# Attention scores as three products of fp32r parts in a fused attention and expert kernel

### What does this kernel compute?

```python
q = (lat @ Wq).reshape(b, n, HEADS, DHEAD).transpose(0, 2, 1, 3)
k, v = np.split(ctx @ Wkv, 2, axis=-1)                # then by heads, as q
k = apply_rope(k, cos, sin)        # [x1*cos - x2*sin, x2*cos + x1*sin]
attn = einsum('bhnd,bhsd->bhns', q, k) * scale
attn = softmax(clip(attn, -11.0, 11.0))
x = x + (einsum('bhns,bhsd->bhnd', attn, v) -> [n, INNER]) @ Wo + bo
# then: top-2 of 8 experts by logits, gelu(h @ w1 + b1) @ w2 + b2, weighted, added to x
```

### What does the change do?

Queries and rotated keys are kept as a rounded part (fp32r, by ScalarE) and a remainder (by VectorE), and the scores are three fp32r products of these; unit 0 keeps whole f32 queries and keys. For the room this takes, the exponentials have three half-unit buffers where they had four, the raw weights lie elsewhere, and the matrix that spreads the last reciprocals is loaded and copied in the last unit. In eight units the queries are projected before the values. Clips, scalings and the remainders come in a new order on VectorE, and the first routing is decided in the last unit. Cut to its core:

```diff
-REST = 9
+REST = 8
-W_HI_UNIT = (6, 7, 9, 10)
+W_HI_UNIT = (3, 7, 9, 10)
+QUERIES_FIRST = (3, 5, 7, 8, 9, 10, 11, 12)
-        e_buf = sb("e_buf", [P, 2, 2 * GH * 2 * NQ])
-        k_rot = sb("k_rot", [P, 2, 2, NK])
+        e_buf = sb("e_buf", [P, 3, GH * 2 * NQ])
+        k_hi = sb("k_hi", [P, 2, 2, NK])
+        k_lo = sb("k_lo", [P, 2, 2, NK])
-        q_sb = sb("q_sb", [P, 2, 2, NQ])
+        q_hi = sb("q_hi", [P, 2, 2, NQ])
+        q_lo = sb("q_lo", [P, 2, 2, NQ])
 # TensorE, scores
-                    for half in range(2):
+                    terms = [(k_first[:, half, :], q_whole[:, half, :]) for half in range(2)]
+                    if n:
+                        terms = [(kp[:, n % 2, half, :].bitcast(F32R), qp[:, n % 2, half, :].bitcast(F32R))
+                                 for half in range(2) for kp, qp in ((k_hi, q_hi), (k_hi, q_lo), (k_lo, q_hi))]
+                    for i, (kp, qp) in enumerate(terms):
                         for h in range(GH):
                             rows = slice(32 * h, 32 * h + 32)
                             ins = mm(bank(h)[:, (kt % 2) * NQ:(kt % 2 + 1) * NQ],
-                                     k_rot[rows, n % 2, half, kt * P:(kt + 1) * P], q_sb[rows, n % 2, half, :],
-                                     start=(half == 0), stop=(half == 1))
+                                     kp[rows, kt * P:(kt + 1) * P], qp[rows, :],
+                                     start=(i == 0), stop=(i == len(terms) - 1))
 # TensorE, weigh
-                pe.wait_ge(q_done, min(n + 3, UNITS))
+                pe.wait_ge(q_done, min(n + 2, UNITS - 1))
 # TensorE, slot
+                if n in QUERIES_FIRST:
+                    queries(n + 2)
                 if n + 1 < UNITS:
                     values(n + 1, 0)
                     values(n + 1, 1)
 # ScalarE
+                    copy(flat(q_hi[:, n % 2, :, :]).bitcast(F32R), bank(at)).then_inc(q_hi_done, 1)
+            def keys_hi(n):
+                after(act, scores_done, 2 * n - 2)
+                for half in range(2):
+                    act.wait_ge(k_turned, 2 * (n - 1) + half + 1)
+                    copy(k_hi[:, n % 2, half, :].bitcast(F32R), ps[KEY_P][:, half, :]).then_inc(k_hi_done, 1)
-                if n == 1:
-                    act.wait_ge(in_rest, REST * 16)
-                    copy(flat(sel_head[:]), head_raw).then_inc(sel_done, 1)
+                if n == UNITS - 1:
+                    act.wait_ge(in_head, 16)
+                    copy(flat(sel_head), head_raw).then_inc(sel_done, 1)
 # VectorE
+            def keys_lo(n):
+                after(dve, scores_done, 2 * n - 2)
+                for half in range(2):
+                    dve.wait_ge(k_hi_done, 2 * (n - 1) + half + 1)
+                    ins = v.tensor_tensor(k_lo[:, n % 2, half, :].bitcast(F32R), ps[KEY_P][:, half, :],
+                                          k_hi[:, n % 2, half, :], ALU.subtract)
+                ins.then_inc(rope_done, 1)
+            def queries_lo(n, at=QUERY_B):
+                dve.wait_ge(q_hi_done, n)
+                v.tensor_tensor(flat(q_lo[:, n % 2, :, :]).bitcast(F32R), bank(at), flat(q_hi[:, n % 2, :, :]),
+                                ALU.subtract).then_inc(q_done, 1)
 # VectorE, slot
+                    rotate_sum(n + 1)
+                clip(n, 0, 0)
+                if more:
+                    keys_lo(n + 1)
                 clip(n, 0, 1)
                 clip(n, 1, 0)
+                if n in QUERIES_FIRST and not late:
+                    queries_lo(n + 2)
                 clip(n, 1, 1)
+                if n + 2 < UNITS and not (n in QUERIES_FIRST and not late):
+                    queries_lo(n + 2)
                 if n == UNITS - 1:
+                    route(0, "weigh")
+                    route(0, "spread")
-                if n == ROUTE_UNIT[3]:
-                    route(0, "choose")
-                    route(0, "weigh")
-                    route(0, "spread")
...
```

More of the change, by code:

```diff
@@ L112 @@
 THIRD_AT = (5, 8)
-ROUTE_AT = (9, 10, 16)
+ROUTE_AT = (10, 11, 16)
 FINISH_AT = 22
@@ L185, in build @@
         minus = sel_sum_minus[:, G * 32:]
-        sel_head = sb("sel_head", [P, PAIRS, P], F32R)
         iota = sb("iota", [P, TT, E])
@@ L202, in build @@
         comb = sb("comb", [P, TT, 2 * E])
-        w_raw = e_buf[:, 1, 0:3 * INNER].rearrange("p (i n) -> p i n", n=INNER)
-        head_raw = flat(o_sb[:, 0:4, :])
+        w_raw = [w_ffn_raw[:, 0:INNER], w_ffn_raw[:, INNER:2 * INNER], e_buf[:, 2, 0:INNER]]
+        head_raw = flat(rope_s[:])
+        sel_head = k_lo[:, 0, :, :].bitcast(F32R).rearrange("p f k -> p (f k)").rearrange("p (a n) -> p a n", n=P)
+        k_first = e_buf[:, 2, INNER:INNER + 2 * NK].rearrange("p (f k) -> p f k", f=2)
+        q_whole = e_buf[:, 1, 0:2 * NQ].rearrange("p (f q) -> p f q", f=2)
         c_rows = cT_all[:].rearrange("p a (t d) -> p (a t) d", d=D)
@@ L214, in e_at @@
         def e_at(n, r):
-            at = r * GH * 2 * NQ
-            return e_buf[:, n % 2, at:at + GH * 2 * NQ].rearrange("p (h k q) -> p h k q", k=2, q=NQ)
+            return e_buf[:, (2 * n + r) % 3, :].rearrange("p (h k q) -> p h k q", k=2, q=NQ)
         def key_order(w, odd):
@@ L244, in build @@
         b2_lo = x_parts[:, 0, 1, 0:D]
-        act_out = e_buf[:, 0, 0:BUF * CH].rearrange("p (n t) -> p n t", t=CH)
-        mid = e_buf[:, 0, BUF * CH:2 * BUF * CH].rearrange("p (n t) -> p n t", t=CH)
+        act_out = e_buf[:, (2 * UNITS - 3) % 3, :].rearrange("p (n t) -> p n t", t=CH)
+        mid = w_ffn_raw[:, 0:BUF * CH].rearrange("p (n t) -> p n t", t=CH)
         yT = rope_s[:, 0, :]
@@ L263, in build @@
         LOGITS_B = (4, 2, 2)
+        COMB_TURN_B = (2, 3, 3)
         in_ctx0 = sem("in_ctx0")
@@ L298, in build @@
         k_turned = sem("k_turned")
+        k_hi_done = sem("k_hi_done")
+        q_hi_done = sem("q_hi_done")
+        q_first = sem("q_first")
+        in_head = sem("in_head")
         rope_done = sem("rope_done")
@@ L373, in _ @@
             sp.dma_start(vec_sb[:], vecs).then_inc(in_first, 16)
-            sp.dma_start(w_raw[:, 0, :], wk).then_inc(in_qkv[0], 16)
-            sp.dma_start(w_raw[:, 1, :], wq).then_inc(in_qkv[1], 16)
+            sp.dma_start(w_raw[0], wk).then_inc(in_qkv[0], 16)
+            sp.dma_start(w_raw[1], wq).then_inc(in_qkv[1], 16)
             sp.dma_start(cos_sb[:], cos_t).then_inc(in_rope, 16)
             sp.dma_start(sin_sb[:], sin_t).then_inc(in_rope, 16)
-            sp.dma_start(w_raw[:, 2, :], wv).then_inc(in_qkv[2], 16)
+            sp.dma_start(w_raw[2], wv).then_inc(in_qkv[2], 16)
             sp.dma_start(c_rows[:, KT:, :], ctx_in[1:].rearrange("b (t p) d -> p (b t) d", p=P)).then_inc(in_more, 16)
@@ L381, in _ @@
             rest = [
-                (head_raw, consts[:, C_HEAD:C_HEAD + PAIRS * P]),
                 (sel_sum_minus[:], consts[:, C_SEL:C_HEAD]),
@@ L393, in _ @@
             assert len(rest) == REST
+            sp.wait_ge(w_lo_done, 3)
+            sp.wait_ge(rest_lo_done, 5)
             sp.dma_start(w_ffn_raw[:], w1_t).then_inc(in_up, 16)
@@ L403, in _ @@
             spread_reciprocals(2)
+            sp.wait_ge(rope_done, UNITS)
+            sp.dma_start(head_raw, consts[:, C_HEAD:C_HEAD + PAIRS * P]).then_inc(in_head, 16)
             for i, (t0, t1) in enumerate(PIECES):
@@ L487, in scores @@
                         pe.wait_ge(rope_done, n + 1)
-                    pe.wait_ge(q_done, n + 1)
+                    if n:
+                        pe.wait_ge(q_done, n)
+                    else:
+                        pe.wait_ge(q_first, 1)
                 elif n == 0:
@@ L504, in weigh @@
                 pe.wait_ge(v_done, 2 * n + 2)
-                pe.wait_ge(q_done, min(n + 3, UNITS))
+                pe.wait_ge(q_done, min(n + 2, UNITS - 1))
                 if n == ROUTE_UNIT[3]:
                     pe.wait_ge(logits_taken, 1)
-                if n == UNITS - 1:
-                    pe.wait_ge(combT_done, 1)
                 after(pe, pv_taken, n)
@@ L571, in turn_more @@
                 else:
-                    pe.wait_ge(q_done, 1)
+                    pe.wait_ge(q_first, 1)
                     if i == 2:
@@ L600, in route @@
                     for i, t in enumerate(tiles):
-                        ins = turn(to[0:2 * E, i * P:], [comb[:, t, :]])
+                        ins = turn(bank(COMB_TURN_B[r])[0:2 * E, i * P:], [comb[:, t, :]])
                     ins.then_inc(combT_filled, 1)
@@ L638, in slot @@
                 if n + 2 < UNITS:
[L639 to L644, removed]
+                    if n not in QUERIES_FIRST:
+                        if n == 0:
+                            pe.wait_ge(q_done, 1)
+                        for i in range(len(MORE)):
+                            if n == TURN_UNIT[i] and TURN_B[i] == PV_B:
+                                pe.wait_ge(affine, i + 1)
+                        if n == ROUTE_UNIT[2]:
+                            pe.wait_ge(hT_done, 1)
```

(76 more changed lines are left out.)

### What does the profiler show before the change?

One profiled execution on the slowest core, in us unless ns is written; L12 is line 12 of the kernel. 1 busy time (PEld: TensorE's weight loads), 2 busy tenths in 40 slices (PEclk: granted clock), 3 DMA queues, 4 the chain that ended last, 5 costly groups with the idle time before them and its releaser, 6 DMA issues.

```text
span 287.8 us, 6330 instructions
## 1 busy us (share of the span) xinstructions
PE 273.4 (95%) x2507; PEld 208.9 (73%) x2507; DVE 216.8 (75%) x372; ACT 164.3 (57%) x248; POOL 201.7 (70%) x153
## 2 busy tenths in 40 slices
PE   7898899999999999999999999999998996989994
PEld 6686677676876878677777967677774794868882
DVE  6899774968768697666799974999977898465543
ACT  1765976446566754456663535366453453667872
POOL 2357989879699688659688762678855475578882
PEclk9999999999999999999999999999999999899999
DMA  7990000000150000307100000600000000000101
GB/s 199 344 298 2 0 3 0 2 0 2 34 117 2 0 2 16 132 6 169 53 0 2 2 0 4 148 0 2 2 0 3 0 1 0 3 0 1 36 2 36
DMA packets 10893, 11.72 MB, mean 41 GB/s; under 512 B 1072, under 2 KB 9712, under 8 KB 10608
## 3 DMA queue, kind: packets, MB, share of 16 engines
q1 hardware_dynamic: 10592, 11.18, 13.8%
q10 hardware_dynamic: 272, 0.13, 0.2%
HBM read 10.74 MB, written 0.57 MB: 39 GB/s over the span
## 4 chain that ended last, share of the span: by engine, by line
PE 49%; POOL 22%; DVE 11%; issue 11%; ACT 3%; DMA 2%; SPq 1%; POOLq 1%; DVEq 0%; ACTq 0%
PE ps L498 13%; PE ps L517 13%; POOL w_split L1434 9%; POOL half_sum L1350 7%; PE ps L417 6%; PE ps L419 5%; PE ps L418 5%; POOL key_sum L1358 4%; PE ps L562 3%; PE ps L538 2%; DMA e_buf<-wk 2%; DVE e_buf L1050 2%; POOL rstd L1340 1%; PE ps L423 1%; DVE e_buf L1272 1%
## 5 line engine op out<-in xcount | busy, mean ns | idle before, releaser
L1350 POOL TENSOR_TENSOR half_sum<-e_buf 128x512 f32<-128x512 f32 x64 | 92.7, 1470 | 40.2 <-DVE e_buf L1050 40.0
L816 ACT ACTIVATE e_buf<-ps 128x1024 f32<-128x1024 f32 x64 | 63.6, 1026 | 55.3 <-PE ps L498 55.3
L1050 DVE TENSOR_SCALAR e_buf<-e_buf 128x1024 f32<-128x1024 f32 x64 | 62.0, 990 | 33.6 <-ACT e_buf L816 33.6
L498 PE MATMUL ps<-q_sb,k_rot 32*128 32x256 f32 x1024 | 64.5, 387 | 0.7 <-ACT q_sb L800 0.7
L498 PEld LDWEIGHTS ps<-q_sb,k_rot 32*128 32x128 f32 x1024 | 49.3, 184 | 14.5 <-issue 10.6
L517 PE MATMUL ps<-e_buf,v_sb 128*64 128x256 f32 x512 | 58.8, 382 | 0.2 <-issue 0.2
L1434 POOL TENSOR_TENSOR w_split<-e_buf,w_split 128x512 fp32r<-128x512 f32 x31 | 39.7, 1291 | 19.9 <-ACT w_split L946 19.6
L517 PEld LDWEIGHTS ps<-e_buf,v_sb 128*64 128x64 f32 x512 | 35.8, 137 | 21.3 <-issue 5.6
L1358 POOL TENSOR_TENSOR key_sum<-half_sum 128x512 f32<-128x512 f32 x30 | 42.3, 1430 | 3.2 <-PE ps L538 2.2
L1272 DVE TENSOR_TENSOR e_buf<-e_buf,ps 128x512 f32<-128x512 f32 x32 | 21.9, 686 | 16.2 <-ACT e_buf L940 12.6
L940 ACT ACTIVATE e_buf<-ps,b_sb 128x512 f32<-128x512 f32 x32 | 22.0, 688 | 9.0 <-PE ps L419 9.0
(11 more groups left out here) (142 smaller groups left out, 479.8 us busy)
## 6 DMA issues: line engine op xcount, KB each, us to landing
o_scaled<-recips SPq DMA_DIRECT2D x6, 512.0 KB, 6.1
w_ffn_raw<-w_t SPq DMA_DIRECT2D x2, 1024.0 KB, 5.3
cT_all<-ctx_in SPq DMA_DIRECT2D x1, 768.0 KB, 8.9
e_buf<-wk SPq DMA_DIRECT2D x1, 512.0 KB, 5.0
e_buf<-wq SPq DMA_DIRECT2D x1, 512.0 KB, 5.8
e_buf<-wv SPq DMA_DIRECT2D x1, 512.0 KB, 7.1
o_sb<-consts SPq DMA_DIRECT2D x1, 512.0 KB
wo_sb<-wo SPq DMA_DIRECT2D x1, 512.0 KB
```

The source lines that it names most:

```text
L498: ins = mm(bank(h)[:, (kt % 2) * NQ:(kt % 2 + 1) * NQ], k_rot[rows, n % 2, half, kt * P:(kt + 1) * P], q_sb[rows, n % 2, half, :], start=( ...
L816: nc.scalar.activation(e_at(n, r)[:, 2 * i:2 * i + 2, :, :].rearrange("p h k q -> p (h k q)"), flat(ps[i][:, :, :]), ACT.Exp, scale=SCALE) ...
L1050: v.tensor_scalar(e, e, E_MIN, E_MAX, ALU.max, ALU.min).then_inc(clip_done, 1)
L1350: ins = nc.gpsimd.tensor_tensor(half_sum[:, r, heads, :], e[:, heads, 0, :], e[:, heads, 1, :], ALU.add)
```

### What were the times without the change?

| | |
|---|---|
| median of 3 runs | 287.49 us (287.45 to 289.19) |
| profiled execution: time, span | 289.61 us, 287.8 us |
| granted TensorE clock, mean | 0.994 of full speed |
| PE, DVE, ACT, POOL busy | 273.4, 216.8, 164.3, 201.7 us |
| PE weight loads busy | 208.9 us |

### What did the forecast say?

TensorE's pace of 11.45 us a unit was to give way to VectorE's 10.86: about 0.6 us over 14 units, 8.3 us, less about 1 at the start, so 287.5 - 7 = 280.5, say 281 us, range 273 to 291.

### What happened to the run time?

Change in run time: +5.9%.

The changed kernel takes 305.12 us (median of 4, 303.71 to 305.75) against 287.66 us: ratio 1.0588, 95% interval 1.0533 to 1.0643. It is 17.5 us slower.

The account below looks back on a forecast made before the run.

Parts of the forecast that it names:

- Products in groups of four heads: Scores: twelve groups of four heads at 0.12 us, 1.44 us a half-round instead of 1.94, saving TensorE 1.0 us a unit.
- The rival that load and product are issued no faster than 61 ns a pair: Scores: 48 pairs take 2.9 us, thirty half-rounds cost 29 us more, 316 us; all slower outcomes over 1% together 0.21.
- VectorE sets the new pace: Middle units: three subtractions add 2.07 us to VectorE's 8.8 us a unit; its 10.86 us, not TensorE's 10.45, sets the pace.
- 0.6 us a unit left: Middle units: of TensorE's 1.0 us saving about 0.6 us remains under VectorE's pace, 8.3 us over 14 units.
- The rival that VectorE, nearly full, makes TensorE wait: Each unit: TensorE waits for VectorE, a smaller loss than 316 us, unpriced; all slower outcomes over 1% together 0.21.
- ScalarE has room: Middle of the kernel: ScalarE, busy 22.5 of 40 us, can take two more copies per unit.
- The start costs about 1 us: First unit: VectorE already holds up the start, so about 1 us of the gain is given back.
- the moved selection matrix and routing cancel: Start and last unit: the selection matrix copy leaving the start and the routing moved into the last unit about cancel.

### Why was the prediction wrong?

The main cause of the measured 17.5 us: making the parts puts work on VectorE and ScalarE, in their order, ahead of what TensorE waits for. Three products of the rounded parts, with no key copies and no remainders made, gave a faster kernel, 281.6 us against 287.3. With all parts made and the old order it took 307.9 us, 26 us more. Of these, ScalarE's rounded key copies cost 8.7 us by themselves (290.3 us), and VectorE's remainders another 17.6 on top. In the change's own order, leaving the remainders out brought 305.1 down to 294.5 us.

How the remainders' share divides between VectorE's time and the wait for the remainder itself is settled only in part. Subtractions on VectorE that nobody waits for cost 15.1 us by themselves (295.0 us), but at 38.7 us of VectorE where the remainders take 29.3, and with GpSimd slowed beside them; no run had exactly their load off the path. TensorE's waits for the remainder of the keys come to 10.0 us in the trace of the old order, and in that of the change to 3.2 us, all at the start: after that, by the trace, TensorE waits for what VectorE and ScalarE do later, not for the remainder itself.

- **Products in groups of four heads: right, the size too small.** The prediction took twelve groups at 0.12 us, 1.44 us a half-round of scores, 1.0 us a unit. The groups ran at 0.12 us, but the first and the last took 0.22 and 0.23, so 1.63 us against 1.94 before: 0.62 us a unit, 9.3 us of TensorE's time over thirty half-rounds. The products alone gained 5.7 us of it by the medians. The Trainium skill ("TensorE: Matmul & The Clock Gate", The mechanism) states that weight loads overlap running products only where their row groups differ. For the four heads, each in its own row group, the trace agrees: four loads and four products in 0.12 us. The "only" it does not bear out, as the projections' loads over all 128 rows ran beside products too (a load from 124.38 to 124.57 us in the trace before, a product from 124.38 to 124.66).
- **The rival that load and product are issued no faster than 61 ns a pair: did not happen.** 48 pairs took 1.63 us, 34 ns each.
- **"VectorE sets the new pace", 10.86 us a unit: this is the step that failed.** The prediction divided VectorE's busy time by the units and added 2.07 us for the remainders, as if that work could be spread over the whole time. The price was right (three remainders at 0.68 us), the pace was not. From 120 to 160 us of the changed kernel VectorE was busy for 79% only, and yet the slots from weighing to weighing took 11.0 to 19.9 us, where they took 10.2 to 16.0 before. VectorE's clips wait for exponentials that wait for scores; its rotation of the next keys comes behind them; TensorE's next values wait for that rotation. Before, the rotation in the slot of unit 3 was over at 57.3 us, when TensorE still had scores to do; after, at 60.7 us, when TensorE had none left, with the end of the rounding, a clip and the remainder still to come. Where VectorE also does statistics, scalings or the splitting of weights, TensorE waits for it: unit 3's slot lost 4.9 us and unit 11's 3.8 us (2.0 of it a wait for a scaling, with products at a granted clock of 0.79 behind it), more than half of the 12.5 us lost between the first and the last weighing.
- **The ordinary slots gave nothing back either.** The prediction had 0.6 us a unit left. With the products alone such a slot took 10.84 us (124.71 to 135.55) where it had been 11.45; in the changed kernel it took 11.55 (136.82 to 148.37). In seven slots of the changed kernel TensorE waits some 0.7 us for ScalarE's copy of the values, since the query projections no longer stand between the values and the keys, which share a PSUM pair.
- **The rival that VectorE, nearly full, makes TensorE wait: it came true in kind.** The prediction named it as a smaller loss, in each unit, put no price on it, and gave all slower outcomes together a chance of 0.21. With ScalarE's held-up queue it is the main loss, and it falls mostly on a few slots.
- **"ScalarE has room", 22.5 of 40 us busy: this failed too.** It had the time, but not the place. The key copies stand ahead of the copy that empties the bank of the weighed values. When VectorE is late, ScalarE stands still (14.1 us in seven waits in the changed kernel), and TensorE, which needs the bank, waits with it (9.3 us in six waits). With only the copies moved behind that job, and no remainders made, the time fell from 290.3 to 283.6 us. The Trainium skill ("TensorE: Matmul & The Clock Gate", Architectural detail: the array is 16× 32×32, not 1× 128×128) calls ScalarE's and VectorE's queues strictly first in, first out; the trace agrees, with a ready 0.59 us copy held back for 4.2 us (57.9 to 62.1).
- **The start costs about 1 us: too little.** The first weighing came 2.2 us later; TensorE waited 3.2 us for the first remainder of keys, where it had waited 0.7 us for rotated keys. The stretch behind the last weighing grew by 1.3 us, where the prediction had the moved selection matrix and routing cancel; the granted clock there was 0.95 instead of 0.98, which may be all of it.
- **Places of scalings and queries: not the cause.** Put back, each alone gave 306.9 and 304.2 us, all of the old order together 307.9, against 305.1: other waits took the place of those that went.
- **The clock followed.** The mean granted clock fell from 0.994 to 0.978, in slices behind TensorE's waits. That is at most (0.022 x 303.8) - (0.006 x 287.8) = 5 us of full-speed time, a part of the loss above and not a further cause: with the products alone it was 0.994.

### What carries over to other kernels?

When one engine is full, an addition to the others is not priced by their busy shares: follow, slot by slot, the order of their instructions from what the full engine produces to what it needs next, and take the slots with extra work, not the mean. On an engine that works in order, an instruction that waits for a late partner belongs behind everything that is ready and that others wait for. To price a faster form of a step, run it once without the making of its operands, and then the making alone; here that gave 5.7 us less and then 26 us more, which no share of busy time showed.

### What did the runs show of the hardware?

The same subtraction, 128x512 f32 to fp32r on VectorE, took 0.674 to 0.692 us when one operand came from PSUM (thirty key remainders of the changed kernel), and 0.677 to 2.868 us when both came from SBUF (thirty in the run with subtractions of tables that nobody waits for), with GpSimd adding tiles from SBUF in the long ones: two that began at 46.7 us beside it took 2.91 us together, two that began at 61.9 us, with GpSimd idle from 62.0 us on, took 1.29. GpSimd's adds of two tiles of exponentials slowed as well, from a median of 1.29 us with the products alone to 1.67 us in that run. The Trainium skill ("SBUF — State Buffer", Who interferes with whom) states that a VectorE instruction with two SBUF inputs contends with a GpSimd instruction that reads SBUF, and that one with at most one SBUF input does not, outside VectorE's two-port modes. For these subtractions the numbers agree.

TensorE's clock fell after a wait here. The timeline of the changed kernel right after TensorE's wait of 3.27 us, which ended at 62.77 us:

```profile
62.99 0.32 PE L434 MATMUL ps<-x_parts,w_split 128*128 128x256 f32 x1
63.11 0.41 PE L435 MATMUL ps<-x_parts,w_split 128*128 128x256 f32 x1
63.32 0.42 PE L433 MATMUL ps<-x_parts,w_split 128*128 128x256 f32 x1
63.53 0.41 PE L434 MATMUL ps<-x_parts,w_split 128*128 128x256 f32 x1
```

The products follow at 0.12 us at first and then at 0.21: the lower of the two levels, 1.2 instead of 2.4 GHz. The granted clock was 1.00 from 57.8 to 62.8 us, 0.50 from 63.3 to 66.3 us and 0.84 in the mean from 64 to 72 us.
